# A WKV and mixture-of-experts kernel: the routing stage in another order, with the residual added on TensorE

### What is the reference?

```python
k = layernorm(x); v = ctx_2048
def step((aa, bb, pp), (kt, vt)):          # per channel, over the tokens
    y = (e^(pp-q) * aa + e^(u+kt-q) * vt) / (e^(pp-q) * bb + e^(u+kt-q))
    ...                                     # aa, bb decay by w = -exp(time_decay)
x1 = x + scan(step)
h = rmsnorm(layernorm(x1)) * norm_w         # 1024 tokens x 256
scores = softmax(h @ gate_w.T); topk_w, topk_ids = top_k(scores, 4); topk_w /= sum(topk_w)
# slots: each expert takes its picks in order of token, at most C = 2*N/E = 256 of them
buf[expert, slot] = h[token]
act = silu(buf @ w13[..., :128]) * (buf @ w13[..., 128:])
routed[token] += (act @ w2)[expert, slot] * topk_w
out = x1 + layernorm(x1) + routed + (silu(h @ shared_gate) * (h @ shared_up)) @ shared_down
```

### What was edited?

The first stage's lists are reordered: the statistics of a tile come one round after its scan, its row numbers two rounds after, and the Newton steps and the quotient stand at the end of the same round as the scan. TensorE multiplies x_all by the identity into the same PSUM bank as Y, so x1 lies in PSUM and VectorE adds no residual. The one-hot masks are bf16, VectorE keeps their running sum in `earlier`, TensorE adds slot0 in PSUM. The statistics of tiles 2 to 7 move behind the first numerator. On GpSimd ident's affine_select comes ahead of the iotas, the bit steps come after the first scales (the same two steps as before, now in a helper, `first_scales`), the power steps stand between two pairs of scatters, and partition_all_reduce is replaced by a transpose and a VectorE maximum over one partition. The factor of the RMS epsilon goes into nws. The loads of the shared experts are issued behind the zeros.

```diff
-        PO = bank[6][:, 64:64 + E]
-        TOT = bank[6][:, 128:128 + E]
+        PO = bank[7][:, 0:E]
+        TOT = bank[7][:, 128:128 + E]
+        TOPT = bank[7][0:1, 384:384 + P]
...
+            pool.wait_ge(s["consts"], 8)
+            first_scales(0, 0, FIRST)
             pool.memset(bit[:, :], 1.0).then_inc(s["bit_set"], 1)
             for i in range(4):
                 odd = bit[:, :].rearrange("p (g o n) -> p g o n", o=2, n=1 << i)[:, :, 1, :]
                 pool.wait_ge(s["bit_set"], i + 1)
                 pool.tensor_scalar(odd, odd, float(1 << (1 << i)), None, ALU.mult).then_inc(s["bit_set"], 1)
-            pool.wait_ge(s["consts"], 9)
-            for n, (lo, hi) in enumerate(((0, FIRST), (FIRST, B))):
-                pool.wait_ge(s["mv1_done"], hi)
-                pool.tensor_scalar(ve1[:, lo:hi], mv1[:, lo:hi, 1], LN_EPS, 1.0, ALU.add, ALU.mult).then_inc(s["ve1_done"], 1)
-                pool.wait_ge(s["ve1_done"], n + 1)
-                pool.tensor_tensor(rstd1[:, lo:hi], ve1[:, lo:hi], neg_half[:, lo:hi], ALU.pow).then_inc(s["rstd1_done"], 1)
+            first_scales(1, FIRST, B)
...
-            run([(2, norm_scales), (4, scatter)])
-
-
-            pool.wait_ge(s["slot_max_done"], 1)
-            pool.partition_all_reduce(slot_top[:, :], slot_max[:, :], P, bass.bass_isa.ReduceOp.max).then_inc(s["slot_top_done"], 1)
+            for b in range(-2, B):
+                if b >= 0:
+                    scatter(b, range(0, K // 2))
+                if b + 2 < B:
+                    norm_scales(b + 2)
+                if b >= 0:
+                    scatter(b, range(K // 2, K))
...
-            run([(-2, exp_k), (2, shifts), (2, normed), (0, first_reciprocal),
-                 (2, normed_T), (2, base)])
+            run([(0, first_reciprocal), (1, shifts), (1, normed), (1, base), (1, normed_T), (-2, exp_k)])
...
-            def residual(b, j):
-                dve.wait_ge(s["yt_ready"], b + 1)
-                if b >= 2:
-                    dve.wait_ge(s["base_ready"], b - 1)
-                dve.tensor_tensor(x1[:, j, :], YT[j], x_all[:, b, :], ALU.add).then_inc(s["x1_ready"], 1)
...
-                dve.bn_stats(st2[:, j, :], x1[:, j, :]).then_inc(s["st2_done"], 1)
+                dve.bn_stats(st2[:, j, :], YT[j]).then_inc(s["st2_done"], 1)
...
-                dve.tensor_copy(picks[:, b, 0, :], idx8[:, b, 0:K]).then_inc(s["picks_copied"], 1)
-                dve.wait_ge(s["picks_copied"], b + 1)
-                dve.max(n_row[:, b, TAG:RW], picks[:, b].rearrange("p g k -> p (g k)")).then_inc(s["expert_ready"], 1)
+                dve.max(n_row[:, b, TAG:RW], picks[:, b, :].rearrange("p (g n) -> p g n", g=2)[:, :, 0:K])\
+                    .then_inc(s["expert_ready"], 1)
...
-            def picks_mask(b, j):
+            def earlier_picks(b, j):
                 dve.wait_ge(s["onehot_done"], b + 1)
-                with nc.allow_low_precision("zeros and ones"):
-                    dve.tensor_reduce(mask[:, b, :], onehot[:, j, :, :].rearrange("p k e -> p e k"), AX.X, ALU.add)\
-                        .then_inc(s["mask_ready"], 1)
-
-            def next_slots(b, j):
+                if b >= 1:
+                    dve.wait_ge(s["pos_ready"], b)
+                with nc.allow_low_precision("whole numbers up to 8"):
+                    dve.tensor_tensor(earlier[:, 1 - j], earlier[:, j], onehot[:, j], ALU.add).then_inc(s["earlier_done"], 1)
+
+            def picked_slots(b, j):
                 dve.wait_ge(s["pos_ready"], b + 1)
-                dve.tensor_tensor(slots[:, j, :], PO, slot0[:, :], ALU.add).then_inc(s["slots_done"], 1)
-
-            def picked_slots(b, j):
-                dve.wait_ge(s["slots_done"], b + 1)
-                dve.tensor_tensor(picked[:, j], onehot[:, j, :, :], slots[:, j, :].unsqueeze(1).to_broadcast([P, K, E]),
+                dve.tensor_tensor(picked[:, j], onehot[:, j, :, :], PO.unsqueeze(1).to_broadcast([P, K, E]),
                                   ALU.mult).then_inc(s["picked_done"], 1)
...
-            run([(0, scan), (3, top_logits), (0, num_den), (3, top_experts), (1, newton_product), (3, picks_in_order),
-                 (1, newton_step), (3, one_hot), (1, quotient), (3, picks_mask), (-1, times_v), (-1, others_stats), (0, others_shift), (1, residual),
-                 (3, next_slots), (1, stats), (3, picked_slots), (1, mean_var), (3, slot_numbers), (1, variances)])
+            run([(0, scan), (0, num_den), (-1, times_v), (0, others_stats), (1, stats), (1, mean_var), (1, variances),
+                 (2, top_logits), (2, top_experts), (2, picks_in_order), (2, one_hot), (2, earlier_picks),
+                 (0, newton_product), (0, newton_step), (0, quotient), (0, others_shift), (2, picked_slots), (2, slot_numbers)])
...
+                dve.wait_ge(s["topT_ready"], 1)
+                dve.tensor_reduce(slot_top[:, :], TOPT, AX.X, ALU.max).then_inc(s["slot_top_done"], 1)
...
+            def residual_in(b, j):
+                if b == 0:
+                    pe.wait_ge(s["x0_in"], 16)
+                if b == FIRST:
+                    pe.wait_ge(s["x1_in"], 16)
+                if b >= 2:
+                    pe.wait_ge(s["base_ready"], b - 1)
+                nc.tensor.matmul(YT[j], ident[:, :], x_all[:, b, :], start=True, stop=False)
+
             def to_tokens(b, j):
                 pe.wait_ge(s["y_ready"], b + 1)
-                if b >= 2:
-                    pe.wait_ge(s["x1_ready"], b - 1)
                 for h in range(HC):
-                    last = nc.tensor.transpose(YT[j][:, h * P:(h + 1) * P], Y[:, j, h, :], ident[:, :])
-                last.then_inc(s["yt_ready"], 1)
+                    last = nc.tensor.matmul(YT[j][:, h * P:(h + 1) * P], Y[:, j, h, :], ident[:, :], start=False,
+                                            stop=(h == HC - 1))
+                last.then_inc(s["x1_ready"], 1)
...
             def positions(b, j):
-
-                pe.wait_ge(s["mask_ready"], b + 1)
                 if b >= 1:
-                    pe.wait_ge(s["slots_done"], b)
-                last = nc.tensor.matmul(PO, tri[:, :], mask[:, b, :], start=True, stop=(b == 0))
-                for earlier in range(b):
-                    last = nc.tensor.matmul(PO, ones[:, :], mask[:, earlier, :], start=False, stop=(earlier == b - 1))
+                    pe.wait_ge(s["picked_done"], b)
+                    pe.wait_ge(s["earlier_done"], b)
+                nc.tensor.matmul(PO, ident[:, :], slot0[:, :], start=True, stop=False)
+                for k in range(K if b else 0):
+                    nc.tensor.matmul(PO, ones[:, :], earlier[:, j, k, :], start=False, stop=False)
+                pe.wait_ge(s["onehot_done"], b + 1)
+                for k in range(K):
+                    last = nc.tensor.matmul(PO, tri[:, :], onehot[:, j, k, :], start=False, stop=(k == K - 1))
                 last.then_inc(s["pos_ready"], 1)
 
-            run([(2, normed_to_channels), (1, to_tokens), (3, positions), (-1, to_channels), (2, logits)])
+            run([(-1, to_channels), (0, residual_in), (2, positions), (1, normed_to_channels), (0, to_tokens), (1, logits)])
...
+            pe.wait_ge(s["slot_max_done"], 1)
+            nc.tensor.transpose(TOPT, slot_max[:, :], ident[:, :]).then_inc(s["topT_ready"], 1)
```

More of the change, by code:

```diff
@@ L34 @@
 REST_AT = (6, 10)
+RMS_MEAN = (1.0 + RMS_EPS) ** -0.5
 XB = 6
@@ L71, in xattn_moe @@
         slot_max = sb("slot_max", [P, 1])
-        slot_top = sb("slot_top", [P, 1])
-        overflow = sb("overflow", [P, 1], I32)
-        fix_count = sb("fix_count", [P, 1], I32)
+        slot_top = sb("slot_top", [1, 1])
+        overflow = sb("overflow", [1, 1], I32)
+        fix_count = sb("fix_count", [1, 1], I32)
         ident = sb("ident", [P, P])
@@ L100, in xattn_moe @@
         ve1 = sb("ve1", [P, B])
+        eps2 = sb("eps2", [P, 2])
+        nws = sb("nws", [P, HC])
         rstd1 = sb("rstd1", [P, B])
@@ L126, in xattn_moe @@
         top8 = sb("top8", [P, B, 8])
-        idx8 = sb("idx8", [P, B, 8], U32)
-        picks = sb("picks", [P, B, 2, K], I32)
+        picks = sb("picks", [P, B, 16], I32)
         ew = sb("ew", [P, B, K])
@@ L131, in xattn_moe @@
         rsum = sb("rsum", [P, B])
-        onehot = sb("onehot", [P, 2, K, E])
-        mask = sb("mask", [P, B, E], BF16)
-        slots = sb("slots", [P, 2, E])
+        onehot = sb("onehot", [P, 2, K, E], BF16)
+        earlier = sb("earlier", [P, 2, K, E], BF16)
         picked = sb("picked", [P, 2, K, E])
@@ L236, in _ @@
                                  zeros.rearrange("p (e c) -> p e c", e=2)).then_inc(zeroed[a], 16)
+            sp.dma_start(sgu[:, :, 0, :], sh_gate.rearrange("(h p) f -> p h f", p=P)).then_inc(s["sh_in"], 16)
+            sp.dma_start(sgu[:, :, 1, :], sh_up.rearrange("(h p) f -> p h f", p=P)).then_inc(s["sh_in"], 16)
             sp.dma_start(sdn[:, :], sh_down).then_inc(s["sdn_in"], 16)
@@ L300, in _ @@
```

(84 more changed lines are left out.)

28 lines of the change are left out of this document (10 added, 18 removed).

### What does the profiler show before the change?

The page is one execution under the profiler, slowest core; times in us unless marked ns, Lnnn a source line. Parts: engine busy times, 40 slices in busy tenths (PEclk is TensorE's granted clock), DMA queues, the critical chain, the costliest instruction groups (busy, mean ns, idle before and its releaser), DMA issues.

```text
span 195.9 us, 2707 instructions
## 1 busy us (share of the span) xinstructions
PE 124.1 (63%) x671; PEld 105.4 (54%) x671; DVE 116.3 (59%) x398; ACT 82.4 (42%) x226; POOL 106.4 (54%) x133
## 2 busy tenths in 40 slices
PE   0012235644645435939999999999999997005692
PEld 0001124432443334718979989989998985004481
DVE  2009788999998836232786867587658851003360
ACT  2012556667455443113556767577546610000002
POOL 3061111078777787730277777777777777773000
PEclk9999999999999999995899999999999999755569
DMA  5999999999999983279569998477642121159974
GB/s 128 319 354 340 340 340 338 349 349 375 368 371 371 374 310 116 97 197 270 139 182 274 311 331 246 112 214 201 179 135 72 65 74 48 42 154 280 354 237 137
DMA packets 42801, 46.50 MB, mean 237 GB/s; under 512 B 4169, under 2 KB 40725, under 8 KB 42780
## 3 DMA queue, kind: packets, MB, share of 16 engines
q1 hardware_dynamic: 37584, 37.17, 62.3%
q0 software_dynamic: 4608, 8.54, 12.4%
q10 hardware_dynamic: 588, 0.53, 0.8%
HBM read 27.95 MB, written 22.45 MB: 257 GB/s over the span
## 4 chain that ended last, share of the span: by engine, by line
PE 36%; POOL 22%; issue 22%; DMA 9%; DVE 7%; POOLq 1%; ACT 1%; ACTq 0%; DVEq 0%
PE bank L896 16%; POOL rows_in L343 14%; PE bank L913 8%; POOL rows_out L356 5%; PE bank L883 4%; PE bank L956 4%; DMA w_all<-rows_out 3%; DMA rows_out<-w_all,pick_idx 3%; DMA xg<-rows_in 2%; DVE S L559 2%; PE bank L864 2%; POOL rs L334 1%; DMA rows_in<-n_row,slot_all 1%; DVE st L518 1%; DVE ND L572 1%
## 5 line engine op out<-in xcount | busy, mean ns | idle before, releaser
L356 POOL DMA_INDIRECT rows_out<-w_all,pick_idx x64 | 62.5, 976 | 24.3 <-issue 16.8
L896 PE MATMUL bank<-xT,w_all 128*128 128x128 f32 (+2 forms) x256 | 42.8, 313 | 0.3 <-issue 0.2
L896 PEld LDWEIGHTS bank<-xT,w_all 128*128 128x128 f32 x256 | 37.6, 200 | 1.9 <-issue 1.6
L343 POOL DMA_INDIRECT rows_in<-n_row,slot_all x32 | 31.8, 992 | 9.4 <-issue 9.4
L475 ACT ACTIVATE xT<-bank,cols 128x256 f32<-128x256 f32 x64 | 26.8, 470 | 17.2 <-PE bank L883 16.9
L913 PE MATMUL bank<-w_all,act_t 128*128 128x256 f32 x92 | 25.4, 383 | 0.2 <-DVE act_t L753 0.2
L753 DVE TENSOR_TENSOR act_t<-sg,bank 128x256 f32<-128x256 f32 x32 | 13.5, 421 | 16.3 <-ACT sg L480 15.8
L757 DVE COPY w_all<-bank 128x512 f32<-128x512 f32 x32 | 22.0, 688 | 1.0 <-PE bank L913 0.6
L956 PE MATMUL bank<-w_all,v_all 128*128 128x256 f32 x32 | 12.3, 565 | 14.8 <-DMA w_all<-rows_out 14.8
L788 DVE SCALAR_TENSOR_TENSOR base_all<-w_all,base_all 128x256 f32<-128x256 f32 x16 | 6.7, 480 | 21.0 <-DMA w_all<-rows_out 21.0
L956 PEld LDWEIGHTS bank<-w_all,v_all 128*128 128x128 f32 x32 | 9.1, 294 | 17.9 <-DMA w_all<-rows_out 15.9
(11 more groups left out here) (117 smaller groups left out, 199.2 us busy)
## 6 DMA issues: line engine op xcount, KB each, us to landing
w_all<-in_L_ffn_w_dram SPq DMA_DIRECT2D x12, 1024.0 KB, 14.0
rows_in<-xT SPq DMA_DIRECT2D x32, 264.0 KB, 5.7
xg<-rows_in SPq DMA_DIRECT2D x32, 264.0 KB, 3.4
w_all<-rows_out SPq DMA_DIRECT2D x3, 1024.0 KB, 6.1
rows_out<-w_all,pick_idx POOLq DMA_INDIRECT x64, 4.4
w_all<-rows_out SPq DMA_DIRECT2D x4, 256.0 KB, 4.3
x_all<-in_x_dram SPq DMA_DIRECT2D x1, 768.0 KB, 6.5
v_all<-in_ctx_dram SPq DMA_DIRECT2D x1, 768.0 KB, 8.5
```

The costliest lines, as they stand in the source:

```text
L343: pool.indirect_dma_start(rows_in, bass.IndirectOffsetOnAxis(ap=slot_all[:, b, k:k + 1], axis=0), n_row[:, b, :], None)\
L356: pool.indirect_dma_start(rows_out, bass.IndirectOffsetOnAxis(ap=pick_idx[:, e, a:a + 1], axis=0), yo[e][:, a, :], None, bounds_check=PICK ...
L896: last = nc.tensor.matmul(FG[j][:, a, 0:slots], w13_all[:, expert(e), h, a, :], xT[:, j, h, 0:slots], start=(h == 0), stop=(h == HC - 1))
```

### How fast was the old version?

| | us |
|---|---|
| median of 3 runs | 196.43 (196.1 to 197.3) |
| the profiled execution | 197.69 |
| its span | 195.9 |

### Did it help?

| | before | after |
|---|---|---|
| median of 10 runs, same chip | 196.23 us (195.56 to 197.3) | 190.17 us (189.53 to 193.29) |
| span of the profiled execution | 195.9 us | 187.8 us |
| VectorE busy | 116.3 us | 114.6 us |
| GpSimd busy | 106.4 us | 106.7 us |
| TensorE matmul busy | 124.1 us | 134.5 us |

What follows compares the result with a forecast made beforehand. The prediction took GpSimd to bound both the routing and the expert stage. Its terms: 196.4 - 5.8 (earlier first scatter) + 1.2 (power steps) - 0.5 (GpSimd maximum dropped) = 191.3 us, range 188.3 to 194.0.

Steps and rivals of the forecast that it cites:

- at most 0.8 us for the operation: Expert stage: dropping the GpSimd maximum gives at most the 0.8 us between the first expert's result and first output scatter.
- 5.8 at the first scatter: Routing stage: the first scatter into rows_in starts at 34.2 us instead of 40.04, minus 5.8 us.
- 1.2 for the power steps: Routing stage, GpSimd: six power steps instead of five between the scatters, one with a wait, plus 1.2 us.
- term of 1.3 us: Kernel start: the first scan no longer waits for GpSimd's four bit steps, 1.3 us.
- a shift of the first scatter carries through: Routing to expert stage: both are GpSimd-bound, so an earlier first scatter should carry through.
- VectorE's round was to shrink to 5.4 us: Routing stage: VectorE's round loses residual, cast, mask reduction and slot addition, about 1.1 us, gains a smaller sum: near 5.4 us.
- The feared way to a slower kernel: Before the first expert: earlier scatters and row loads stand behind weight loads until about 72 us; with extra steps, 197.5 us.
- 0.5 for the operation: Expert stage: the gain taken for dropping the GpSimd maximum, 0.5 us out of at most 0.8 us.

### Why the time was right and the reasons were not

**What moved the time was the removal of one GpSimd operation, and through the start of the kernel, not through its own place.** With partition_all_reduce replaced by a transpose and a VectorE maximum and nothing else changed, the kernel took 190.1 us, against 190.17 us for the full change and 196.2 us before. With everything changed but this operation put back it took 195.82 us, a ratio of 0.9985 (0.9947 to 1.0023) to the kernel before. With the operation in its program GpSimd is idle for 8.8 to 12.0 us ahead of its first iota or affine_select, even where the operation itself stands at the very end and nobody uses its result (11.99 us); without it, the first of them starts at 2.2 to 2.3 us. With the removal alone, 8.7 us of lead at the first scales became 6.5 us at the first scan, since the statistics in front of that scan waited 2.09 us for a load of x, and from there the 6.5 us were carried to the last tile.

**The prediction took at most 0.8 us for the operation: this is the step that failed.** It priced the removal by the time between the first expert's result and its scatter, near the operation's own place. There the removal gave nothing: the scatter starts 0.8 us after VectorE's copy ends in both kernels (95.96 and 96.78 us before, 89.45 and 90.24 us after). The 6.17 us of idle time ahead of the operation before lay in a stretch in which GpSimd had nothing to do. The row that held the gain was in the first microseconds of GpSimd's timeline: an idle time of 8.78 us ahead of the first iota, with no releaser but "issue", and no instruction named that ended it. The prediction does not speak of it and kept it for both kernels: it put the first scan at 15.9 us, where the kernel before had it at 18.4 us and the changed kernel at 9.3 us.

The Trainium skill, page "GPSIMD Engine Reference", section 2.1 Instruction dispatch, says that kernels for GpSimd's cores can be loaded at runtime, and that the first call to a freshly loaded one pays about 6 us more, with no instruction in the profile to show it. The idle times ahead of the operation, 5.92 to 6.25 us in the four programs that have it in the middle, agree with that in size. The idle time at the start, 8.8 to 12.0 us, is another one; the runs show that it comes and goes with the operation, and they do not show its mechanism.

**The order of the stages was to give 4.6 us (5.8 at the first scatter, less 1.2 for the power steps); with the operation in place it gave 0.3 us in one run and 1.0 us in another (ratios 0.9985 and 0.995), and without the operation nothing.** Three terms of it can be checked, in the run that has the new order, the operation, and the iotas first as before:

- The start: the scales in front of the four bit steps. The scales start 1.02 us after the first iota instead of 2.48 us (14.54 - 13.52 against 13.44 - 10.96). That term of 1.3 us held. In the change itself it gave nothing: there the scales wait for the statistics of the first tiles, and start at 4.91 us, against 4.75 us with the removal alone and the bit steps in front.
- The first scatter: from the first scales to it, the new order takes 23.7 us (38.22 - 14.54; 28.57 - 4.91 without the operation) and the old one 26.6 us (40.04 - 13.44). That is 2.9 us, not the 4.5 that were left of the 5.8. Most of what is missing lies in one round. Moved back by the 2.56 us by which its first iota is later, this run has its scans at 16.4, 23.5 and 28.2 us, against the predicted 15.9, 23.0 and 27.9, and the first scatter at 35.7 us against 34.2. The round behind the third scan took 6.4 us (30.80 to 37.20 us), where the prediction counted on 5.4.
- What comes behind it: from the first scatter to the last tile's first scatter, the old order takes 40.4 us and the new one 41.4 us (79.66 - 38.22). The 1.1 us are near the 1.2 that were booked, but only in part for the reason given: four scatters take 5.77 us with a power step among them and 5.06 us without, so one more step is 0.7 us, and the rest is not separated.

So 1.5 + 2.9 - 1.1 = 3.3 us would be left at the last tile's first scatter; but the wait at the start was 2.5 us longer in the new order (11.27 against 8.78 us; the cause stays open), and 0.8 us came out there (79.66 against 80.42 us). Behind that, TensorE came to the first experts later than their rows, its first expert matmul started 1.1 us later than before (90.32 against 89.25 us), and the 0.8 us were gone.

In the change itself, without the operation, the new order's lead over the old order at the first scatter, 4.9 us (28.57 against 33.49 us), was cut to 1.35 us at the last tile (72.53 against 73.88 us), since tile 1 waited 4.18 us for the zeros. Behind that the DMA engines were full: their busy share from 72.5 to 75 us was 1.01, against 0.60 with the removal alone, and the second expert's rows landed at 82.42 instead of 81.05 us, 1.4 us later although the scatters had come earlier. Nothing was left.

**That a shift of the first scatter carries through did not hold either.** The first scatter came 11.5 us earlier, the last tile's 7.9 us, and the experts' first 6.5 us.

**VectorE's round was to shrink to 5.4 us and did not shrink.** With four steps gone and one small sum added it takes 6.29 and 6.16 us (scans at 27.57, 33.86 and 40.02 us) against 6.03 us. Two stretches of VectorE's timeline show why; the kernel before, around the Newton steps:

```profile
41.20 0.41 DVE L582 SCALAR_TENSOR_TENSOR DR<-ND,R 128x256 f32<-128x256 f32 x1
41.52 0.17 DVE L636 CAST picks<-idx 128x4 int32<-128x4 uint32 x1
41.73 0.17 DVE L638 MAX8 n_row<-picks 128x8 f32<-128x8 int32 x1
41.81 0.42 DVE L589 SCALAR_TENSOR_TENSOR R<-DR,R 128x256 f32<-128x256 f32 x1
42.15 0.29 DVE L642 TENSOR_TENSOR onehot<-iota_e,n_row 128x128 f32<-128x128 f32 x1
42.35 0.42 DVE L596 TENSOR_TENSOR Y<-ND,R 128x256 f32<-128x256 f32 x1
```

and after:

```profile
38.24 0.42 DVE L585 SCALAR_TENSOR_TENSOR DR<-ND,R 128x256 f32<-128x256 f32 x1
38.70 0.42 DVE L592 SCALAR_TENSOR_TENSOR R<-DR,R 128x256 f32<-128x256 f32 x1
39.16 0.42 DVE L599 TENSOR_TENSOR Y<-ND,R 128x256 f32<-128x256 f32 x1
39.50 0.28 DVE L648 TENSOR_TENSOR picked<-onehot,bank 128x128 f32<-128x128 bf16 x1
```

Where a step needs the one just before it, the next starts 0.46 us later, when it has ended (38.24 to 38.70 to 39.16); where it does not, it starts 0.32 to 0.34 us later, inside it (41.20 to 41.52, 39.16 to 39.50). The old order wove the two chains, and from DR to Y three other steps fitted into 1.15 us; the new one puts DR, R and Y behind one another and takes 0.92 us for these three alone. What the four removed steps saved, 0.96 us, went into such gaps: from start to start, the steps common to both rounds took 5.07 us before and 6.02 us after (the rounds from 38.97 and from 33.86 us). The busy time can't show it, because overlapping instructions are counted once: 5.8 us in a round before, 5.9 to 6.0 us after. The Trainium skill, page "VectorE: DVE Perf Modes", section Rules for kernel authors, advises for chained VectorE steps to minimize their count and not the semaphores. Here three steps fewer in all and more neighbours that wait for each other gave a longer round; the measurement decides, for this kernel.

**The feared way to a slower kernel was real, and small.** That the earlier scatters would stand in the weight loads' traffic was named as the strongest way to 197.5 us. The engines were full to 75 us instead of about 72. From the start of the last tile's first scatter to the end of the row load that the experts waited for it took 9.89 us instead of 7.75 us, so 2.1 us out of a lead of 7.9 were lost there. With the wait for the zeros moved two tiles back, the kernel took 189.22 us: the last tile's scatter came 2.3 us earlier than in the changed kernel, its landing 1.2 us earlier.

**That the time fell so near the forecast is chance**: 4.6 us were booked for the order and 0.5 for the operation, and 6.1 us came from the operation alone. Two things held: the new order puts the first three scans 7.1 and 4.7 us apart, where 7.1 and 4.9 us were predicted; and GpSimd's 64 scatters in the expert stage set the end in both kernels, a shift of their first by 6.5 us coming out as 6.1 us.

### What carries over to other kernels?

Look at the first microseconds of each engine: an idle time with no releaser, ahead of cheap instructions, may belong to an operation somewhere else in that engine's program, and is priced by taking that operation out. When a change bundles an order and a removal, price each by its own rows, and ask where the next cap stands before a lead at the first tile is carried to the end: here leads were cut by a load of the inputs, by a wait for zeros, by full DMA engines, and by another engine that came later than the rows. Removing steps from an engine shortens its round only if the steps that are left don't become neighbours that wait for each other.

### What did the runs show of the hardware that was not expected?

- A program with GpSimd's partition_all_reduce anywhere has GpSimd idle for 8.8 to 12.0 us ahead of its first iota or affine_select, memsets before them not affected (five programs); without it there is none (three programs).
- The same operation had 5.9 to 6.3 us of idle time ahead of itself in the middle of a program (four programs), and 9.64 us at its end, where a register load and a branch stand in front of it too.
- The changed kernel with the operation added behind everything else, unused, was 1.3% slower than the kernel before, and 1.7% slower than the changed kernel with the operation in the middle (199.09 against 195.82 us).
- The landing of one indirect scatter took 2.44 us while the DMA engines moved 120 GB/s (busy share 0.41, kernel before), 4.59 us at 287 GB/s (0.80, changed kernel), and 5.75 us at 349 GB/s (0.98, with the wait for the zeros moved).
- Two VectorE steps of 0.42 us start 0.46 us apart where the second needs the first, and 0.32 to 0.34 us apart where it does not.
